# Wavelet-gated upsampling and a 1x1 convolution: single rows of m through the convolution, row interpolation on ScalarE and VectorE, and m stored in two planes

## The diff under test

The scratch m becomes two planes, of even and of odd padded rows. A load brings two odd rows to partitions 64 to 127 and three even rows to 0 to 63, five rows where two loads of four overlapping rows were made. TensorE multiplies every row once with the unscaled weights (`mix_m`), 20 matmuls of 64 x 64 by 64 columns for two tiles instead of 10 of 128 x 64 by 128, into two banks: `mixed_low` and `mixed_high`. ScalarE writes q as mixed_low times the first factor (`scale_low`), VectorE adds mixed_high times the second (`add_high`), each for two output rows. The factors are per-partition scalars (`row_w`), and the product `w_rows` is no longer formed. x rows and m rows have one buffer instead of two; the store of an m image is two DMAs of 64 partitions. `conv_x` waits for `scale_low`, `up` for `add_high`. VectorE works in pairs of tiles, and the logarithm and exponential of the variance are apart on ScalarE. The padding rows and the tail rows are stored to the planes in the same way.

```diff
-    f = np.zeros((2, C, PAIRS, 2), np.float32)
+    f = np.zeros((2, C, PAIRS // 2, 2, 2), np.float32)
...
-                f[0, :, pair, g], f[1, :, pair, g] = -a, -b
+                f[pair % 2, :, pair // 2, :, g] = -a, -b
...
-    m_dram = nc.dram_tensor("m_scratch", (NIMG, MPAD, L), F32, kind="Internal").ap()
+    m_planes = [nc.dram_tensor(name, (NIMG, n, L), F32, kind="Internal").ap()
+                for name, n in (("m_even", MPAD // 2 + 1), ("m_odd", MPAD // 2))]
...
-        m_rows = sb("m_rows", [P, 2, B, RG, L])
-        w_rows = sb("w_rows", [P, 2, WCOLS, C])
+        m_rows = sb("m_rows", [P, B, 3, L])
+        row_w = sb("row_w", [P, 2, GPS // B, 2, 2])
...
-        def q_bank(k, h):
-            n = QSEGS[h][1] - QSEGS[h][0]
-            return banks[:, (k + h) % 4, 0:n * P].rearrange("p (s m) -> p s m", s=n)
+        def mixed_low(k):
+            return banks[:, k % 4, 0:NSEG * C].rearrange("p (s c) -> p s c", s=NSEG)
+        mixed_high = banks[:, 5, 0:NSEG * C].rearrange("p (s c) -> p s c", s=NSEG)
+        def q_row(k, g):
+            return q_sb[:, k // 2 % 2, :, g * C:(g + 1) * C]
...
-                sp.dma_start(m_dram[i, 1:1 + MAIN, :].rearrange("(k p) n -> p k n", p=P),
-                             m_out[:, u]).then_inc(m_stored[u], 16)
+                for odd in range(2):
+                    rows = m_planes[1 - odd][i, odd:odd + MAIN // 2, :].rearrange("(k p) n -> p k n", p=HB)
+                    sp.dma_start(rows, m_out[odd:P:2, u]).then_inc(m_stored[u], 16)
...
-            def load_x(step, u, t):
+            def load_x(step, t):
                 b, r = t // RG, t % RG
                 pair = RG * step + r
                 low = tile_row(pair) if isinstance(step, int) else first_row(pair)
-                if not (isinstance(step, int) and step < 2):
-                    sp.wait_ge(y_done, TPS * step - 2 * TPS + t + 1)
-                sp.dma_start(x_rows[r % 2 * C:(r % 2 + 1) * C, u, b, r // 2],
-                             x[b, :, bass.ds(low, 2), :]).then_inc(xr_landed[u][b], 16)
-            def load_m(step, u, b):
-                if not (isinstance(step, int) and step < 2):
-                    sp.wait_ge(q_done[1], TPS // 2 * step - TPS + RG // 2 * b + RG // 2)
-                for s in range(2):
-                    src = m_dram[b * C:(b + 1) * C, bass.ds(RG * step + s, RG), :]
-                    sp.dma_start(m_rows[s * C:(s + 1) * C, u, b], src).then_inc(mr_landed[u][b], 16)
+                if not (isinstance(step, int) and step == 0):
+                    sp.wait_ge(y_done, TPS * step - TPS + t + 1)
+                sp.dma_start(x_rows[r % 2 * C:(r % 2 + 1) * C, 0, b, r // 2],
+                             x[b, :, bass.ds(low, 2), :]).then_inc(xr_landed[b][r // 2], 16)
+            def load_m(step, b):
+                if not (isinstance(step, int) and step == 0):
+                    sp.wait_ge(mixed, GPS * step - GPS + GPS // B * (b + 1))
+                for odd in range(2):
+                    n = 2 if odd else 3
+                    src = m_planes[odd][b * C:(b + 1) * C, bass.ds(RG // 2 * step, n), :]
+                    sp.dma_start(m_rows[odd * C:(odd + 1) * C, b, 0:n], src).then_inc(mr_landed[b], 16)
...
-            def conv_m(p, k):
-                p, k = p + k // (2 * TPS), k % (2 * TPS)
-                u, b, r = k // TPS, k % TPS // RG, k % RG
+            def mix_m(n, k):
+                n, k = n + k // TPS, k % TPS
+                b, r = k // RG, k % RG
                 if r == 0:
-                    pe.wait_ge(mr_landed[u][b], 2 * 16 * p + 2 * 16)
-                if k % TPS == 0:
-                    pe.wait_ge(wr_done, 2 * p + u + 1)
-                for h in range(2):
-                    if not (isinstance(p, int) and p == 0 and k < 4):
-                        pe.wait_ge(y_copied, 2 * TPS * p + k - 3 + h)
-                    for s in range(*QSEGS[h]):
-                        low = SEGLOW[s]
-                        for t in range(2):
-                            last = nc.tensor.matmul(q_bank(k, h)[MB * t:MB * t + MB, s - QSEGS[h][0], :],
-                                                    m_rows[:, u, b, r + t, low:low + MB],
-                                                    w_rows[:, u, 2 * (r + t):2 * (r + t) + 2, :].rearrange("p g c -> p (g c)"),
-                                                    start=True, stop=True)
-                    last.then_inc(q_done[h], 1)
-            def conv_x_ready(p, k):
-                u, b, r = k // TPS, k % TPS // RG, k % RG
-                if r == 0:
-                    pe.wait_ge(xr_landed[u][b], 16 * RG * p + 16 * RG)
-                for copied in q_copied:
-                    pe.wait_ge(copied, TPS * p + k // 2 + 1)
+                    pe.wait_ge(mr_landed[b], 32 * n + 32)
+                if not (isinstance(n, int) and n == 0 and k < 4):
+                    pe.wait_ge(y_copied, TPS * n + k - 3)
                 pe.sem_inc(unit_open, 1)
-            def conv_x(k):
-                u, b, r = k // TPS, k % TPS // RG, k % RG
+                for s, low in enumerate(SEGLOW):
+                    for t, odd, slot, dst in ((0, 0, r // 2, mixed_low(k)), (1, 1, r // 2, mixed_low(k)),
+                                              (0, 1, r // 2, mixed_high), (1, 0, r // 2 + 1, mixed_high)):
+                        last = nc.tensor.matmul(dst[MB * t:MB * t + MB, s, :],
+                                                m_rows[odd * C:(odd + 1) * C, b, slot, low:low + MB],
+                                                w_cent[odd * C:(odd + 1) * C, :],
+                                                start=True, stop=True, skip_group_check=True)
+                last.then_inc(mixed, 1)
+            def conv_x(n, k):
+                b, r = k // RG, k % RG
+                pe.wait_ge(xr_landed[b][r // 2], 32 * n + 32)
+                pe.wait_ge(low_scaled, 2 * GPS * n + k + 2)
+                if not (isinstance(n, int) and n == 0 and k < 4):
+                    pe.wait_ge(y_copied, TPS * n + k - 2)
+                pe.sem_inc(unit_open, 1)
                 for g in range(2):
                     for t in range(2):
                         rows = slice(t * C, (t + 1) * C)
                         nc.tensor.matmul(y_bank(k + t)[g * C:(g + 1) * C, :], w_cent[rows, :],
-                                         x_rows[rows, u, b, r // 2, g, :],
+                                         x_rows[rows, 0, b, r // 2, g, :],
                                          start=True, stop=False, skip_group_check=True)
-            def up(k):
-                for s, (w0, n) in enumerate(SEG):
+            def up(n, k):
+                pe.wait_ge(q_made, 2 * GPS * n + k + 2)
...
-            def copy_q(p, k):
-                act.wait_ge(q_done[0], TPS * p + k // 2 + 1)
+            def scale_low(p, k):
+                if k % TPS == 0:
+                    act.wait_ge(wr_done, 2 * p + k // TPS + 1)
+                act.wait_ge(mixed, TPS * p + k // 2 + 1)
                 if not (isinstance(p, int) and p == 0 and k < 4):
                     act.wait_ge(y_done, 2 * TPS * p + k - 2)
-                nc.scalar.copy(q_sb[:, k // 2 % 2, QSEGS[0][0]:QSEGS[0][1]], q_bank(k, 0)).then_inc(q_copied[0], 1)
+                w = row_w[:, k // TPS % 2, k % RG // 2, 0]
+                for g in range(2):
+                    nc.scalar.mul(q_row(k, g), mixed_low(k), w[:, g:g + 1]).then_inc(low_scaled, 1)
...
-            def row_weights_of(p, u, first=False):
-                if not first:
-                    dve.wait_ge(q_done[1], TPS * p + TPS // 2 * u - TPS // 2)
-                f = rows_f[:, bass.ds((2 * p + u) * WCOLS, WCOLS)]
-                nc.vector.tensor_tensor(w_rows[:, u], f.unsqueeze(2).to_broadcast([P, WCOLS, C]),
-                                        w_cent[:].unsqueeze(1).to_broadcast([P, WCOLS, C]),
-                                        ALU.mult).then_inc(wr_done, 1)
+            def row_weights_of(p, u):
+                nc.vector.tensor_copy(row_w[:, u].rearrange("p r j g -> p (r j g)"),
+                                      rows_f[:, bass.ds((2 * p + u) * WCOLS, WCOLS)]).then_inc(wr_done, 1)
...
-            def copy_q(p, k):
-                dve.wait_ge(q_done[1], TPS * p + k // 2 + 1)
-                if not (isinstance(p, int) and p == 0 and k < 4):
-                    dve.wait_ge(y_done, 2 * TPS * p + k - 2)
-                nc.vector.tensor_copy(q_sb[:, k // 2 % 2, QSEGS[1][0]:QSEGS[1][1]], q_bank(k, 1)).then_inc(q_copied[1], 1)
-            def read_variance(n, u, first):
+            def add_high(p, k):
+                w = row_w[:, k // TPS % 2, k % RG // 2, 1]
+                for g in range(2):
+                    dve.wait_ge(mixed, TPS * p + k // 2 + 1)
+                    dve.wait_ge(low_scaled, 2 * TPS * p + k + g + 1)
+                    nc.vector.scalar_tensor_tensor(q_row(k, g), mixed_high, w[:, g:g + 1], q_row(k, g),
```

(198 more changed lines are left out.)

15 lines of the change are left out of this document (6 added, 9 removed).

## The program it belongs to

```python
aW, dW = _dwt_last(x)               # db4 wavelet along the width, 259 columns
_, u_LH = _dwt_axis(aW, -2)         # then along the height
u_HL, _ = _dwt_axis(dW, -2)
gm = jnp.sqrt(u_LH ** 2 + u_HL ** 2 + 1e-08)
g = 1.0 / (1.0 + gm ** 2 / _K ** 2)
up = lambda t: jax.image.resize(t, (B, C, H, W), method='linear')
u_k = x + up(g * u_LH) + up(g * u_HL)
y = jnp.einsum('bchw,oc->bohw', u_k, conv_w) + conv_b[None, :, None, None]
t = jnp.moveaxis(y, 1, -1)
mu = jnp.mean(t, axis=-1, keepdims=True)
var = jnp.mean((t - mu) ** 2, axis=-1, keepdims=True)
t = (t - mu) / jnp.sqrt(var + _LN_EPS) * ln_w + ln_b
return jnp.moveaxis(jax.nn.relu(t), -1, 1)
```

## The kernel as it stood

| | before |
|---|---|
| time, median of 3 runs | 1855.92 us |
| profiled execution: its own time / its span | 1860.11 / 1858.4 us |
| PE, PEld busy | 94%, 71% |
| DVE, ACT, POOL busy | 75%, 76%, 31% |
| 0 to 640 us: PE busy, DMA share, GB/s | 584.14 us, 0.87, 270 |
| 700 to 840 us: PE busy, DMA share, GB/s | 138.06 us, 0.95, 282 |
| loads of m | 260 of 259.0 KB, 4.7 us to landing |
| loads of x rows | 520 of 256.0 KB, 6.0 us to landing |
| stores of out | 1038 of 128.0 KB, 5.7 us to landing |
| granted TensorE clock, mean | 0.974 |

### One profiled run, no edit

How to read it: one execution, slowest core, us unless ns; L and a number is a source line. 1 busy time by engine, 2 the same in 40 slices (tenths; PEclk the granted TensorE clock), 3 DMA queues, 4 the chain that set the end, 5 groups by cost and what they waited for, 6 DMA issues and landing times.

```text
span 1858.4 us, 131567 instructions
## 1 busy us (share of the span) xinstructions
PE 1744.8 (94%) x53696; PEld 1325.4 (71%) x53696; DVE 1386.4 (75%) x2790; ACT 1403.8 (76%) x2355; POOL 573.0 (31%) x1054
## 2 busy tenths in 40 slices
PE   6899999999999859999999999999999999999994
PEld 6798999999999846666666666666666666666662
DVE  2688888888888536777777777777777777777774
ACT  3799999999999547777777777777777776777774
POOL 0000000000000012454554544545445445455455
PEclk9899999999999779999999999999999999999996
DMA  5699999999999478999999999999999999999984
GB/s 183 224 287 297 290 291 285 287 293 292 287 287 289 137 188 241 297 294 301 298 295 299 300 292 301 298 298 299 293 302 299 293 298 300 291 301 299 300 239 128
DMA packets 285520, 514.45 MB, mean 277 GB/s; under 512 B 36520, under 2 KB 200744, under 8 KB 285480
## 3 DMA queue, kind: packets, MB, share of 16 engines
q1 hardware_dynamic: 235272, 377.40, 69.2%
q0 software_dynamic: 50208, 136.52, 21.9%
HBM read 343.11 MB, written 170.66 MB: 276 GB/s over the span
## 4 chain that ended last, share of the span: by engine, by line
PE 36%; DMA 30%; issue 14%; DVE 10%; ACT 4%; POOL 2%; SPq 2%; POOLq 1%; DVEq 1%; ACTq 0%
DMA out_dram<-z 21%; PE banks L515 13%; DMA y<-in_x_dram 9%; PE banks L526 8%; DVE z L1068 5%; PE banks L665 3%; PE banks L644 3%; DVE z L1014 3%; PE banks L675 3%; PE banks L690 3%; ACT y L848 2%; POOL out_dram L465 2%; PE banks L708 2%; ACT y_sq L844 1%; DVE var L1027 1%
## 5 line engine op out<-in xcount | busy, mean ns | idle before, releaser
L465 POOL DMA_DIRECT2D out_dram<-z x1038 | 566.8, 547 | 607.0 <-DVE z L1014 292.8
L515 PE MATMUL banks<-bands,y 64*64 64x70 f32 x16384 | 476.7, 223 | 47.9 <-DMA y<-in_x_dram 26.3
L515 PEld LDWEIGHTS banks<-bands,y 64*64 64x64 f32 x16384 | 452.9, 134 | 60.2 <-issue 59.6
L526 PE MATMUL banks<-sums,x_rows 64*64 64x70 f32 x16384 | 487.2, 224 | 8.0 <-issue 7.3
L526 PEld LDWEIGHTS banks<-sums,x_rows 64*64 64x64 f32 x16384 | 459.4, 133 | 12.0 <-issue 7.8
L1068 DVE TENSOR_TENSOR z<-banks,y 128x512 f32<-128x512 f32 x520 | 357.2, 688 | 141.2 <-ACT y L848 79.5
L848 ACT ACTIVATE y<-banks,b_scaled,lnw_col 128x512 f32<-128x512 f32 x520 | 407.4, 784 | 0.0
L675 PEld LDWEIGHTS banks<-up_w,q_sb 64*64 64x64 f32 x10400 | 267.9, 133 | 143.0 <-issue 143.0
L838 ACT COPY q_sb<-banks 128x384 f32<-128x384 f32 x260 | 124.4, 478 | 320.8 <-PE banks L644 320.8
L844 ACT ACTIVATE y_sq<-banks,b_cent 128x512 f32<-128x512 f32 x520 | 359.4, 691 | 1.4 <-PE banks L675 0.6
L644 PE MATMUL banks<-w_rows,m_rows 128*64 128x128 f32 x5200 | 342.6, 278 | 18.1 <-DVE w_rows L1007 18.1
(11 more groups left out here) (40 smaller groups left out, 1286.9 us busy)
## 6 DMA issues: line engine op xcount, KB each, us to landing
x_rows<-in_x_dram SPq DMA_DIRECT2D x520, 256.0 KB, 6.0
out_dram<-z POOLq DMA_DIRECT2D x1038, 128.0 KB, 5.7
y<-in_x_dram SPq DMA_DIRECT2D x256, 512.0 KB, 5.1
m_rows<-m_scratch SPq DMA_DIRECT2D x260, 259.0 KB, 4.7
m_scratch<-m_out SPq DMA_DIRECT2D x128, 259.0 KB, 4.9
x_rows<-in_x_dram SPq DMA_DIRECT2D x8, 192.0 KB
sums<-in_bands_dram SPq DMA_DIRECT2D x1, 536.0 KB, 9.1
x_rows<-in_spread_dram SPq DMA_DIRECT2D x1, 512.0 KB
```

What stands on the lines that cost most here:

```text
L465: pool.dma_start(out[b, :, bass.ds(low + g, 1), :].rearrange("c h w -> c (h w)"), z[g * C:(g + 1) * C, u if r >= 0 else 1 - u, t, :]).then ...
L515: last = nc.tensor.matmul(h_bank(q)[HB * c:HB * c + HB, :, HB * k + at:HB * k + at + n], x_in[rows, s, k, P * q + HB * c:P * q + HB * c + HB],
L526: last = nc.tensor.matmul(w_bank(v)[HB * c:HB * c + HB, :, HB * (k // 2) + at:HB * (k // 2) + at + QW], hfilt[rows, s % 2, q, 1 - f, P * b ...
```

## On the chip

Faster: a run takes 5.1% less time than it did.

The changed kernel takes 1760.03 us (median of 4 runs, 1757.06 to 1766.56) against 1857.37 us: ratio 0.9491, 95% interval 0.9435 to 0.9548. That is 97 us less.

A forecast was written before the change was run, and what follows sets the result against it. The prediction saw DMA (98%) and TensorE (99%) as limits side by side in the second stage and counted only the smaller gain, DMA's 85 us. Sum: 1856 - 85 + 15 = 1786 us, range 1750 to 1835 us.

The forecast's parts named there:

- this is the smaller gain, so it counts: Second stage: 26 MB fewer m loads at an unchanged DMA rate save 85 us, less than TensorE's 105, and set the gain.
- TensorE's term: Block of m in the second stage: near 0.8 us instead of 1.24, about 0.4 us less per pair, some 105 us.
- The passes: Second stage, ScalarE's scaling and VectorE's multiply-adds: 0.4 to 0.5 us per pass, each engine near 85 to 90% busy.
- The counter-case: Second stage: conv_x and upsampling wait on queues 0.5 us a pair late, TensorE idles 130 us, about 1885 us; slower 0.08.
- Coupling and split stores, 15 us: A charge of 15 us added to the time for coupling and for the first stage's split stores.

## Looking back

### Why the prediction was right, and which term of it was wrong

It gave 1786 us in 1750 to 1835 and faster at 0.83; measured were 1760. Direction and range held, the sum was 26 us too high, and the limit on which it rested was the wrong one. That the range held even so is in part luck: the two gains between which it chose, 85 us for the bytes and 105 us for TensorE, lay close together. With TensorE's gain in place of the bytes' the same sum gives 1856 - 105 + 15 = 1766 us, and there two wrong sizes, told below, cancel.

**The main cause.** The block of m, TensorE's convolution of the rows of m, became shorter: 40 records of 64 columns on quarter arrays for two tiles instead of 20 records of 128 columns on half arrays (128 x 64). The two output rows of a tile now share one product of each m row, and the factors are applied behind it. Each row goes through twice by the listing, once for `mixed_low` and once for `mixed_high` (not once, as the section on the change has it), where it went through four times. Fewer products and the packing on quarter arrays came together, and no run separates them. With the shape alone put back to 128 x 64 by 128 columns, the changed kernel took 1862.8 us, ratio 1.0067 to the kernel before: the whole gain of 97 us was gone, and the rest of the change alone costs about 12 us. In undisturbed pairs, those in which TensorE has no named wait, the block of m fell from 1.24 to 0.71 us, and the upsampling ahead of it, itself unchanged, from 1.00 to 0.88 us: a block on 64 rows took over from it sooner than one on 128 rows did. The first weight load of m starts 0.09 us before its first matmul in the changed kernel (1212.55 and 1212.64 us) and together with it where the block has 128 rows (1206.97 in the run with the old shape). The Trainium skill, TensorE: Matmul & The Clock Gate, section "The mechanism", says under "What overlaps and what doesn't" that a weight load overlaps running matmuls only where its row group differs. The 0.12 us and the later load are in accord with that, but no run here separates the weight load from the rest of the hand-over.

**The step that failed: "this is the smaller gain, so it counts".** The prediction took the 0.98 share of the DMA engines for a limit beside TensorE's 99%, and let the 26 MB saved, 85 us at an unchanged rate, cap the gain. The rate was not fixed. Loading eight rows in the changed kernel moved 318 GB/s instead of 299 and took 1765.45 us, ratio 0.9541 against 0.9491 with five rows; loading five in the kernel before gave ratio 1.001. So 23 MB of the 26 were worth nothing in the kernel before (0.1% slower, within the noise), and in the changed one 5 us by the times or 9 us by the ratios, which is not clear of the noise. With two fifths of the block of m left out instead, and all bytes loaded, the kernel before took 1777.7 us, ratio 0.9577, at a DMA share of 1.00 and 319 GB/s. The Trainium skill, Perfetto Trace Analysis, section "Identifying the Most-Contended Engine", says that 16 engines make occupancy (the busy share) misleading for DMA. The traces agree, with a share of 0.98 at 297 GB/s and of 1.00 at 319.

**TensorE's term.** The block was put at 0.8 us; it took 0.71, and the 0.12 us of the hand-over was not seen. So 0.64 us a pair stood to be gained instead of 0.4 (4.35 us for an undisturbed pair before, from 1205.58 to 1209.93 in its timeline, 3.71 after). Measured over the stage are 0.39, since 0.25 us were given back. Over 260 pairs that is 166 us to be gained and 65 lost again.

**Where the 0.25 us went.** Once in each step of four pairs TensorE stands 0.67 us for `r_parts`, the reciprocal deviations of earlier tiles, 29.3 us in the 700 us from 900 to 1600; that is 0.17 us a pair. The kernel before shows no such wait. That VectorE comes to it later for its two multiply-adds (544 ns each) and its order by pairs is argued from the timeline, not isolated. With the old, longer block in the changed kernel, and the same passes and order, no such wait is named. That the engines' passes hold part of the gain is shown by cutting the block of m by a further two fifths in the changed kernel: it gave 23 us instead of 72, with TensorE, VectorE and ScalarE all near 91% busy. The other 0.08 us a pair lie in pauses that the trace does not name: one pair of the four takes 3.97 us instead of 3.71 without a named wait. Their cause stays open.

**The passes.** The scaled pass of ScalarE and the multiply-add of VectorE were put at 0.4 to 0.5 us and took 0.53 and 0.54; the busy shares came out as forecast (85 to 90% forecast, 87 and 88% measured). The counter-case, TensorE idle by 0.5 us a pair for queues that run late, did not come: of waits of this kind for q the trace from 900 to 1600 names 0.3 us.

**Coupling and split stores, 15 us.** The last wavelet matmul started at 634.5 to 640.6 us in the four kernels profiled with the m image stored by two DMAs, and at 625.5 to 632.3 in the four that store it by one: 638.8 against 629.4 on average, 9 us later. That is a comparison across executions; the store alone was not isolated. The transition gave most of it back: the first x matmul of the second stage started at 674.2 us on average in the kernels with two DMAs (668.2 to 680.3) and at 672.8 in the others (669.3 to 676.9), no difference clear of the scatter. Fewer loads are issued ahead of the second stage in the changed kernel; that this is the reason was not tested. So the split store cost next to nothing in the end, and the coupling, the 0.25 us a pair above, cost 65 us. The prediction charged 15 us for both, 50 too little. It also put TensorE's gain 61 us too low, 105 us against 166, so that the two errors nearly cancel.

### What to carry to other kernels

Where two engines look full, cut the work of each by itself before counting both: a DMA share of 0.98 went with a rate that still rose here, while the time from one block's start to the next on TensorE showed the true limit. Where factors differ by output row but the weights do not, forming a product once on a quarter array and scaling it on another engine can beat a full-height contraction that has the factors in its weights; here it also shortened the hand-over from a neighbouring block on 64 rows. When work moves to other engines, price their passes and also the once-a-step results that now come later, since the gain shrinks where the engines meet (23 us instead of 72 for the next cut here).

### What was not expected of the hardware

- The DMA share says little on its own: in the stretch from 1000 to 1100 us it was 0.98 at 297 GB/s in the kernel before, 0.91 at 276 with fewer rows, 0.95 at 299 in the changed kernel, 1.00 at 318 with its eight rows and 1.00 at 319 in the kernel before with a short block.
- 40 records of upsampling took 0.88 us ahead of a block on 64 rows and 1.00 us ahead of one on 128 rows, in the same kernel but for that block.
- Both shapes of the block of m have 2560 columns in all their records, yet 40 records of 64 columns on quarter arrays took 0.71 us, 18 ns each, and 20 records of 128 columns on half arrays 1.24 us, 62 ns each.
